# Last turns of the first stage: one laid list of operations per engine in place of the turn order

### What is the reference?

```python
x = x + cross_attention(layernorm(x), ctx, ctx)      # x: (64, 128, 128), ctx: (64, 120, 128)
h = layernorm(x)
out = swiglu(h, shared_gate_up, shared_down)
probs = softmax(h @ gate_weight.T)                   # 8 experts
top_p, sel = top_k(probs, 2)
top_p = top_p / (sum(top_p) + 1e-8)
cw = sum(top_p[..., None] * one_hot(sel, 8))
for e in range(8):
    out = out + cw[..., e:e+1] * swiglu(h, experts_gate_up[e], experts_down[e])
return x + out
```

### Which lines change?

The six last turns of the first stage (32 to 37) are no longer made by the turn functions. Each engine has a written list of the same operations in another order. On TensorE the waits for free PSUM banks are no longer inside the functions (`free=False`) but stand in the list; all TensorE functions take the flag as `rank` below does. VectorE's part of the first tile's weights (`unit_low`) now stands behind `aggr2_of(31)` and ahead of the rank work of pairs 29 to 31; before, it stood behind turn 36, ahead of the rank work of pair 31. HIGHS_AT and LOWS_AT are gone. Nothing else changes.

```diff
-            for n in range(PAIRS, PAIRS + DEEP):
-                if n == PAIRS + 2:
-                    sp.wait_ge(s["tags_stored"], 16 * TAG_PIECES)
-                    sp.wait_ge(s["shared_stored"], 16 * AHEAD)
-                    for tile in range(AHEAD):
-                        load_rows(tile, tile, True)
-                turn(n)
+            sp.wait_ge(s["tags_stored"], 16 * TAG_PIECES)
+            sp.wait_ge(s["shared_stored"], 16 * AHEAD)
+            for tile in range(AHEAD):
+                load_rows(tile, tile, True)
+
+            load_x_again(27)
+            store_shared(26)
+            load_x_again(28)
+            store_x1(27)
+            load_ctx(31)
+            store_shared(27)
+            load_x_again(29)
+            store_x1(28)
+            store_shared(28)
+            store_x1(29)
+            load_x_again(30)
+            store_shared(29)
+            load_x_again(31)
+            store_x1(30)
+            store_shared(30)
+            store_x1(31)
+            store_shared(31)
...
-            for n in range(PAIRS, PAIRS + DEEP):
-                turn(n)
+
+            scatter(26, 1)
+            scatter(26, 2)
+            scatter(26, 3)
+            var2_of(28)
+            rstd2_of(28)
+            fill_tokens(27)
+            scatter(27, 0)
+            scatter(27, 1)
+            scatter(27, 2)
+            scatter(27, 3)
+            norm2_apply(28, 0)
+            norm2_apply(28, 1)
+            fill_tokens(28)
+            fill_tokens(29)
+            fill_tokens(30)
+            var2_of(29)
+            rstd2_of(29)
+            fill_tokens(31)
+            norm2_apply(29, 0)
+            norm2_apply(29, 1)
+            var2_of(30)
+            rstd2_of(30)
+            norm2_apply(30, 0)
+            norm2_apply(30, 1)
+            scatter(28, 0)
+            scatter(28, 1)
+            scatter(28, 2)
+            var2_of(31)
+            rstd2_of(31)
+            norm2_apply(31, 0)
+            norm2_apply(31, 1)
+            scatter(28, 3)
...
-            for n in range(PAIRS, PAIRS + DEEP):
-                turn(n)
-                if n == HIGHS_AT:
-                    for u in range(UNITS):
-                        unit_high(0, 0, u, 1)
+
+            exps(30, 1, 0)
+            exps(30, 1, 1)
...
+            exps(31, 1, 3)
+            fill_rows(29)
+            top_exp(28)
+            xn2T_out(29)
+            oT_out(31, 1)
+            logits_out(29)
+            top_exp(29)
+            o_fullT_out(31)
+            for u in range(UNITS):
+                unit_high(0, 0, u, 1)
+            fill_rows(30)
+            xn2T_out(30)
+            logits_out(30)
+            top_exp(30)
+            fill_rows(31)
+            xn2T_out(31)
+            logits_out(31)
+            top_exp(31)
...
-            for n in range(PAIRS, PAIRS + DEEP):
-                turn(n)
-                if n == LOWS_AT:
-                    for u in range(UNITS):
-                        unit_low(0, 0, u)
+
+            max_of(30, 0, 0)
+            max_of(30, 0, 1)
+            max_of(30, 0, 2)
...
+            inv_sum_of(30)
+            normalise(30)
+            residual(29)
+            stats2_of(29, 0)
+            stats2_of(29, 1)
+            aggr2_of(29, 0)
+            aggr2_of(29, 1)
+            q_less_max(31, 1)
+            top_of(28)
...
+            inv_sum_of(31)
+            normalise(31)
...
+            next_row_of(28)
+            residual(31)
+            stats2_of(31, 0)
+            stats2_of(31, 1)
+            aggr2_of(31, 0)
+            aggr2_of(31, 1)
+            for u in range(UNITS):
+                unit_low(0, 0, u)
+            row_of_of(29)
+            top_of(30)
+            index_of(30)
+            index_f_of(30)
+            next_row_of(29)
+            less_top_of(30)
...
+            next_row_of(30)
+            rows_f_of(30)
+            rows_i_of(30)
+            top_of(31)
+            index_of(31)
+            index_f_of(31)
+            picks_of(31)
+            picked_of(31)
+            less_top_of(31)
+            exp_sum_of(31)
+            row_of_of(31)
+            next_row_of(31)
+            part_sum_of(31)
+            top_sum_of(31)
+            inv_top_of(31)
+            weights_of(31)
+            pick_rows_of(31)
+            rows_f_of(31)
+            rows_i_of(31)
...
-            def rank(p):
-                if not live(p):
-                    return
-                need(pe, "xT_ready", p + 6, PAIRS)
-                if isinstance(p, int):
-                    need(pe, "exp_done1", 4 * p + 14, 4 * PAIRS)
-                    need(pe, "exp_done0", 4 * p + 14, 4 * PAIRS)
-                    need(pe, "next_row_done", p, PAIRS)
+            def rank(p, free=True):
+                if not live(p):
+                    return
+                if free:
+                    need(pe, "xT_ready", p + 6, PAIRS)
+                    if isinstance(p, int):
+                        need(pe, "exp_done1", 4 * p + 14, 4 * PAIRS)
+                        need(pe, "exp_done0", 4 * p + 14, 4 * PAIRS)
+                        need(pe, "next_row_done", p, PAIRS)
                 need(pe, "picked_ready", p + 1)
                 mm(b_rank[:, 0:2 * EXPERTS], before[:], picked[:].rearrange("q h e -> q (h e)"), stop=False)
...
-            for n in range(PAIRS, PAIRS + DEEP):
-                turn(n)
+
+            need(pe, "o_fullT_ready", 29)
+            maxT(30, 0, free=False)
+            need(pe, "max_done0", 124)
+            score_products(30, 1, free=False)
+            need(pe, "oT_ready1", 30)
...
+            shifted_products(31, 0, free=False)
+            need(pe, "max_done1", 126)
+            project(29, free=False)
+            need(pe, "max_done1", 125)
+            norm2T(28, free=False)
+            need(pe, "o_ready", 31)
+            maxT(31, 1, free=False)
+            need(pe, "exp_done0", 125)
+            attend(31, 0, 0, free=False)
+            need(pe, "exp_done0", 128)
+            o_full(30, free=False)
+            attend(31, 0, 1, free=False)
+            need(pe, "max_done1", 127)
+            router(28, free=False)
+            need(pe, "oT_ready0", 32)
+            need(pe, "exp_done0", 127)
+            need(pe, "o_fullT_ready", 31)
+            shifted_products(31, 1, free=False)
+            need(pe, "x1_done", 30)
+            project(30, free=False)
+            need(pe, "xnT_ready", 29)
+            norm2T(29, free=False)
+            need(pe, "exp_done1", 125)
+            attend(31, 1, 0, free=False)
+            need(pe, "exp_done1", 126)
+            rank(28, free=False)
+            attend(31, 1, 1, free=False)
+            need(pe, "raw_logits_out", 29)
+            router(29, free=False)
+            need(pe, "q_less_ready1", 32)
+            o_heads(31, free=False)
+            need(pe, "exp_done1", 128)
+            o_full(31, free=False)
+            need(pe, "xnT_ready", 30)
+            norm2T(30, free=False)
+            need(pe, "x1_done", 31)
+            project(31, free=False)
+            need(pe, "raw_logits_out", 30)
+            router(30, free=False)
+            need(pe, "next_row_done", 29)
+            rank(29, free=False)
+            need(pe, "next_row_done", 30)
+            rank(30, free=False)
+            need(pe, "xnT_ready", 31)
+            norm2T(31, free=False)
+            need(pe, "raw_logits_out", 31)
+            router(31, free=False)
+            need(pe, "next_row_done", 31)
+            rank(31, free=False)
```

More of the change, by code:

```diff
@@ L57 @@
 LAST = 3
-HIGHS_AT, LOWS_AT = PAIRS + 1, PAIRS + 4
 TURNS_B = (TILES_B - AHEAD) // SLOTS
@@ L636, in _ @@
                 turn(n)
-            for n in range(PAIRS, PAIRS + DEEP):
-                turn(n)
-                if n == HIGHS_AT:
-                    for u in range(UNITS):
-                        unit_high(0, 0, u, 1)
+            exps(30, 1, 0)
+            exps(30, 1, 1)
+            k_out(31, 0, 0)
+            k_out(31, 0, 1)
+            k_out(31, 1, 0)
+            k_out(31, 1, 1)
+            oT_out(30, 0)
+            exps(30, 1, 2)
+            exps(30, 1, 3)
+            fill_rows(27)
+            o_fullT_out(29)
+            oT_out(30, 1)
+            v_out(31)
+            exps(31, 0, 0)
+            exps(31, 0, 1)
+            exps(31, 0, 2)
+            exps(31, 0, 3)
+            fill_rows(28)
+            xn2T_out(28)
+            o_fullT_out(30)
+            oT_out(31, 0)
+            logits_out(28)
+            exps(31, 1, 0)
+            exps(31, 1, 1)
+            exps(31, 1, 2)
+            exps(31, 1, 3)
[16 more added lines that the diff above has]
+            top_exp(31)
             def unit_silu(tile, u):
@@ L973, in _ @@
                 turn(n)
-            for n in range(PAIRS, PAIRS + DEEP):
-                turn(n)
-                if n == LOWS_AT:
-                    for u in range(UNITS):
-                        unit_low(0, 0, u)
+            max_of(30, 0, 0)
+            max_of(30, 0, 1)
```

(252 more changed lines are left out.)

64 lines of the change are left out of this document (38 added, 26 removed).

### What does the profiler show before the change?

One profiled execution on the slowest core, in us unless ns is written; L12 is line 12 of the kernel. 1 busy time (PEld: TensorE's weight loads), 2 busy tenths in 40 slices (PEclk: granted clock), 3 DMA queues, 4 the chain that ended last, 5 costly groups with the idle time before them and its releaser, 6 DMA issues.

```text
span 1434.9 us, 45969 instructions
## 1 busy us (share of the span) xinstructions
PE 1350.5 (94%) x14507; PEld 1262.4 (88%) x14508; DVE 979.8 (68%) x2643; ACT 808.9 (56%) x1772; POOL 576.9 (40%) x565
## 2 busy tenths in 40 slices
PE   5889999999984899999999999999999999999996
PEld 4667777777763799999999999999999999999996
DVE  4678888888874666666666666666666666666663
ACT  3667777777772455555555555555555555555552
POOL 0156665566655333333333333333333333333333
PEclk9999999999995899999999999999999999999998
DMA  1143333322221455555555555555555555554552
GB/s 41 39 133 105 116 105 81 81 76 72 76 74 49 111 122 152 137 144 142 137 141 139 137 139 137 125 135 134 136 136 138 139 139 137 139 137 117 143 134 40
DMA packets 152771, 165.61 MB, mean 115 GB/s; under 512 B 21919, under 2 KB 124058, under 8 KB 152730
## 3 DMA queue, kind: packets, MB, share of 16 engines
q1 hardware_dynamic: 118970, 143.03, 32.9%
q0 software_dynamic: 33760, 22.04, 11.4%
HBM read 132.48 MB, written 32.60 MB: 115 GB/s over the span
## 4 chain that ended last, share of the span: by engine, by line
PE 66%; issue 1%; DVE 1%; POOLq 0%; POOL 0%; ACT 0%; ACTq 0%; DVEq 0%
PE bank L1055 65%; PE bank L1371 2%; POOLq L79 0%; DVE w_tile L898 0%; POOL xn L426 0%; DVE past L998 0%; DVE past L994 0%; DVE skip_f L999 0%; DVE expert_f L996 0%; POOL rstd L417 0%; DVE hidden_unit L1007 0%; PE bank L1284 0%; ACT silu_unit L647 0%; DVE hidden_unit L1010 0%; ACTq L79 0%
## 5 line engine op out<-in xcount | busy, mean ns | idle before, releaser
L487 POOL DMA_INDIRECT out_rows<-weighted,rows_in x206 | 332.5, 1614 | 621.9 <-DVE weighted L1022 569.1
L1055 PE MATMUL bank<-x_high,w_tile 128*128 128x256 f32 x3090 | 570.0, 286 | 5.8 <-DVE x_low L1015 4.6
L1055 PEld LDWEIGHTS bank<-x_high,w_tile 128*128 128x128 f32 x3090 | 481.7, 192 | 6.5 <-issue 6.5
L1055 PE MATMUL bank<-x_low,w_tile 128*128 128x256 f32 x1545 | 437.7, 283 | 0.0
L1055 PE MATMUL bank<-down_weights,hidden_unit 128*128 x3296 | 384.9, 275 | 1.7 <-DVE hidden_unit L1010 1.7
L1055 PEld LDWEIGHTS bank<-down_weights,hidden_unit 128*128 128x128 f32 x3296 | 377.2, 192 | 1.9 <-issue 1.9
L1007 DVE TENSOR_TENSOR hidden_unit<-bank,silu_unit 128x512 f32<-128x512 f32 x309 | 213.7, 692 | 149.9 <-ACT silu_unit L647 134.3
L1055 PEld LDWEIGHTS bank<-x_low,w_tile 128*128 128x128 f32 x1545 | 296.6, 192 | 0.0
L647 ACT ACTIVATE silu_unit<-bank 128x512 f32<-128x512 f32 x309 | 184.6, 597 | 174.6 <-PE bank L1055 174.3
L898 DVE TENSOR_TENSOR w_tile<-raw_tile,w_tile 128x512 fp32r<-128x512 f32 (+1 forms) x412 | 266.3, 647 | 4.1 <-ACT w_tile L598 3.9
L598 ACT ACTIVATE w_tile<-raw_tile 128x512 fp32r<-128x512 f32 (+1 forms) x412 | 244.9, 595 | 4.8 <-DMA raw_tile<-in_up_weights 2.7
(11 more groups left out here) (122 smaller groups left out, 1247.7 us busy)
## 6 DMA issues: line engine op xcount, KB each, us to landing
raw_tile<-in_up_weights SPq DMA_DIRECT2D x103, 512.0 KB, 3.7
raw_tile<-in_up_weights SPq DMA_DIRECT2D x103, 448.0 KB, 4.3
rows_in<-routed_rows SPq DMA_DIRECT2D x103, 130.0 KB, 2.2
x_in<-in_x SPq DMA_DIRECT2D x32, 128.0 KB, 2.3
x_again<-in_x SPq DMA_DIRECT2D x32, 128.0 KB
out_rows<-x SPq DMA_DIRECT2D x32, 128.0 KB, 2.1
routed_rows<-xn SPq DMA_DIRECT2D x32, 128.0 KB
down_weights<-in_down_weights SPq DMA_DIRECT2D x9, 448.0 KB
```

The costliest lines, as they stand in the source:

```text
L487: pool.indirect_dma_start(out[:, :], bass.IndirectOffsetOnAxis(rows_in[slot][:, half, AT_TOKEN:].bitcast(I32), 0), weighted[n][half][:], N ...
L1055: return pe.matmul(o_, l_, r_, start=start, stop=stop)
```

### How fast was the old version?

| what | value |
| --- | --- |
| median of three runs | 1433.63 us |
| the profiled execution's own time | 1436.77 us |
| its span in the profile | 1434.9 us |
| TensorE matmul busy, share of the span | 1350.5 us, 94% |
| VectorE busy | 979.8 us, 68% |
| ScalarE busy | 808.9 us, 56% |
| GpSimd busy | 576.9 us, 40% |

### Faster or slower?

Faster: a run takes 0.61% less time than it did.

The changed kernel took 1425.73 us (median of six runs, 1424.27 to 1427.43); the kernel before, run on the same chips, took 1435.32 us. The ratio is 0.9939, with a 95% interval of 0.9924 to 0.9954: faster by 0.6%, or 8.7 us of 1433.63 us. The two medians of this series lie 9.6 us apart; the ratio with its interval is what the text goes by. The profiled execution's span is 1425.5 us beside 1434.9 us before.

The account below looks back on a forecast made before the run. The prediction took a chain of waits across engines, with no engine full, to bound the last turns. A second-stage start 13 us earlier, with 1 us allowed for unforeseen waits, saves 12.5 us: 1421 us, range 1416 to 1428 us.

Parts of the forecast that it names:

- What bounds the stretch: Last turns: no engine bounds, a chain of waits across engines; moving the first expert product moves the end by as much.
- The residuals: Last pairs: pair 29 at about 431 us, then 5 to 6 us per pair, pair 31 at about 443 us.
- The stretch from the last residual to the first product: From pair 31's residual to the first expert product: 16.5 us instead of 17.9 us, a start near 459.5 us.
- crowded rank work: Before the first expert product: rank work of pairs 29 and 30 crowded into the stretch, so 16.5 us was taken.
- The low weights: Between pair 31's residual and the first expert product: 2.45 us of the first tile's low weights leave the stretch.
- The other side: Last turns: one late operation in fixed lists holds all engines every pair; drain 5 us longer, 1439 us; chance slower 0.03.
- a start 13 us earlier: Start of the second stage: first expert product near 459.5 us instead of 472.83 us.
- the 1 us allowed for unforeseen waits: Last turns: 1 us set aside for waits the lists didn't foresee, leaving 12.5 us saved.

Follow-up runs that it names:

- in the order of the table: GpSimd's list back in turn order 0.9996; GpSimd's list alone new in kernel before 1.0033; pair 28's scatters last 0.9923; low weights back 0.9952; last projection late 0.9961.

### Why was the prediction right in its direction and range, and where its sum missed?

**The main cause.** The last turns are a chain that passes from pair to pair: the residual on VectorE, then variance and normalised rows on GpSimd, then the next pair's residual, which writes the same buffer and needs that pair's projection on TensorE. Before, TensorE ran each projection behind the transposes and the router of the pair ahead, which wait for GpSimd's rows, and GpSimd ran three scatters of pair 28 ahead of the layernorm of pair 30. The changed lists put the projection of pair 30 ahead of the transposes of pair 29, the projection of pair 31 ahead of the router of pair 30 (still behind that pair's transposes), and the layernorm of pair 30 ahead of the scatters. So the residuals of pairs 29, 30 and 31 run at 430.95, 436.25 and 443.73 us instead of 434.14, 443.51 and 454.94 us. That this is the cause, and that GpSimd's list and the others must go together, is shown by the two halves: with GpSimd's list alone put back in turn order the kernel took 1434.21 us (0.9996 of the kernel before). The residual of pair 30 was as early as in the changed kernel, but the variance of that pair then waited 10.5 us for GpSimd behind four scatters, where it waited 2.3 us before and 0.15 us in the changed kernel. With GpSimd's new list alone in the kernel before it took 1439.70 us (1.0033), with TensorE standing 6.00 us at the transposes of pair 28. Together they give 0.9939, 8.7 us. Which of the lists of TensorE, VectorE, ScalarE and SyncE is needed beside GpSimd's was not measured.

**What bounds the stretch.** The prediction said that no engine is full there and that the start of the second stage sets the end one for one. Right: from the last steady turn on, the first expert product moved by 8.8 us and the time by 8.7 us; and from 440 to 460 us of the changed kernel TensorE is busy for 6.2 us, VectorE for 13.2 us and GpSimd for 13.9 us of the 20 us. TensorE's granted clock is 0.50 in both traces from 450 to 460 us, so the clock explains no difference there. Earlier it differs: from 430 to 435 us it is 0.66 before and 1.00 after, and the score products, transposes and projection that stand there ahead of the residual of pair 29 took 1.74, 1.12 and 1.06 us before, where operations of the same shape took 1.15, 0.66 and 0.61 us after. So of the 3 us by which that residual moved, up to 1.5 us can be the clock of this one trace; no run separates it.

**The residuals.** It put the residual of pair 29 at about 431 us, then 5 to 6 us per pair, and that of pair 31 at about 443 us. Measured: 430.95, 436.25 and 443.73 us. Right within 1 us, with some luck in the reasons: the residual of pair 29 was said to be held by GpSimd's rows of pair 28 behind four scatters, but these rows were done at 430.08 us and the residual was released by TensorE's projection, which ended at 430.81 us. The steps are 5.3 and 7.5 us; the last is longer than said, since the output of pair 31 was only ready then.

**The stretch from the last residual to the first product.** This is the step of the prediction that failed. It took 16.5 us for this stretch, the 17.9 us of before less the first tile's low weights, with about 1 us added for crowded rank work. Measured: 463.71 - 443.73 = 20.0 us. Its parts, after beside before: statistics to variance 3.12 us beside 0.15 us; rank to rows on VectorE 0.65 us beside 2.66 us; from there to the first table 1.90 us beside 1.00 us, since weights and sums of pair 31 now stand behind its rank; the tables up to `x_low` 4.8 us beside 4.5 us; the rest the same. The first part, 3.0 us, is the missed term. The prediction read the scatters of pair 28 as something that had been moved out of the way of pair 30 and did not ask whose way they now stood in: they are ahead of pair 31's variance. With them behind pair 31's normalised rows the variance followed by 0.15 us and this stretch took 18.0 us. It gave these scatters no price at all, and one of them has 3.2 us of idle time ahead of it; a like stretch, 3.7 us, was in the trace of before, between 439.95 and 443.62 us.

**The low weights.** The prediction took their full length off the stretch. On the chain that is right (2.3 us when they were put back), but beside them GpSimd's scatters take 1.31 and 1.37 us instead of 0.97 us each, and while GpSimd was on the chain 0.7 us were given back. Net, putting them back moved the first product by 1.25 us only.

**The other side.** The prediction's way to a slower kernel was one operation later than laid, such as the token fills that wait for the scatters of pair 27, which in fixed lists holds all engines in turn, for 1439 us. It did not happen in the changed kernel: the fills of pairs 28 to 30 ran at 430.06 to 430.5 us, ahead of the statistics of pair 29 (done at 432.35 us), and held nothing. Something of the kind did happen when GpSimd's list was new and the others' old, by another operation (the rows of pair 28 behind four scatters). That this took 1439.70 us, so near the number, is chance.

**The sum.** Forecast were 12.5 us from a start 13 us earlier; measured were 8.7 us. The residual of pair 31 came 0.7 us later than said and the stretch behind it was 3.5 us longer; the 1 us allowed for unforeseen waits stood against the 3 us of one. The range took this in.

### What carries over to other kernels?

When the drain of a software pipeline is a chain over several in-order engines, read for each engine what stands ahead of the next operation of the chain, and change the lists together: here GpSimd's new list among old ones lost 4.8 us, the other new lists without it gained nothing that the time can tell, and all together gained 8.7 us. Work that is moved out of the way of one link, as the scatters of pair 28 were, must be followed to the link that it then stands ahead of; behind the last link they cost nothing that was measured. And price an operation beside what will run at the same time: in the changed kernel VectorE's low weights, with both inputs in SBUF, cost GpSimd 0.7 us on the chain.

### What did the runs show of the hardware?

GpSimd stood idle for 3.2 to 3.7 us between the first and the second scatter of pair 28, the 113th and 114th indirect DMA of the kernel, in all seven traces: 3.66 us before, 3.19 us after, 3.19, 3.63, 3.29, 3.26 and 3.32 us in the experiments, in the order of the table. Between other scatters in a row it is 0.30 us. It stayed with this scatter whether pair 28's scatters stood ahead of the variance of pair 30 or of pair 31 or behind all of them, and whatever the other engines did. So it isn't a place in the list. A shorter stretch of the same kind comes exactly 128 indirect DMAs later in all seven traces, 2.1 to 2.8 us between the 241st and the 242nd, where the kernel waits for nothing between the two halves of a tile and the other tiles show 0.3 us. Both stand at the same number of indirect DMAs in every trace, whatever the time or the list. What they are, the traces don't say, and no run changed the number of scatters ahead of them.

VectorE's low weights (four operations with both inputs in SBUF, 2.3 us in all) can slow GpSimd beside them: in the changed kernel a scatter takes 1.31 to 1.37 us instead of 0.97 us, and with the scatters moved behind pair 31's rows the variance takes 0.51 us instead of 0.27 us and the power behind it 0.94 us instead of 0.72 us. It does not happen each time: in the kernel before, two scatters beside the same four operations took 0.96 and 0.95 us. The Trainium skill, page "SBUF — State Buffer", section "SBUF: two separate sides", says that VectorE and GpSimd share one pair of ports, which a VectorE operation with two SBUF inputs locks against GpSimd operations that read SBUF, the later one waiting until the first is done. The trace agrees in kind: the GpSimd operations that grow do so by 0.2 to 0.4 us each, which is less than one of the four VectorE operations (about 0.6 us), and none is held for all four.
